# A dense tile's own rows enter its sum through its byte counts instead of a product with the identity

## The chip, the cores and the metric

One core of one Trainium2 chip. The metric is device time in microseconds of one execution of the whole program. TensorE is called PE in the profile (PEld its weight loads), VectorE DVE, ScalarE ACT, GpSimd POOL, SyncE SP.

## What is computed

A graph network of two GIN layers over 6250 nodes and 106,250 edges, then a feed-forward block with eight experts, all with residual sums. The change concerns the neighbour sum of the two GIN layers:

```python
def _gin_conv(x, src, dst, n, W1, b1, gamma, beta, W2, b2):
    agg = jax.ops.segment_sum(x[src], dst, num_segments=n)
    h = x + agg
    h = jax.nn.relu(_batchnorm(h @ W1 + b1, gamma, beta))
    return jax.nn.relu(h @ W2 + b2)
...
h = _batchnorm(x, g0, b0)
h = _gin_conv(h, src, dst, n, W1a, b1a, g1, bt1, W1b, b1b)
h = jax.nn.relu(h)
h = _gin_conv(h, src, dst, n, W2a, b2a, g2, bt2, W2b, b2b)
```

`x + agg` has two terms: the node's own row, and the rows of its neighbours. The kernel multiplies by W1 first, so what is summed is `h @ W1`.

## The kernel before, in words

The 6250 nodes are 50 tiles of 125. The rows `h @ W1` of all of them stay in SBUF (`H2`, called parts in the trace), each as a high and a low float32r part side by side, 512 columns; they are stored to a table in HBM too. The destination tiles are summed in two ways.

**Dense tiles** (the first 30). For a destination tile a matrix of edge counts, 50 source tiles x 125 destinations, is built as bytes (`STAGED`, two buffers, staged_counts in the trace): VectorE makes one-hot windows (L1513, L1515), TensorE multiplies them (`build_pair`, L1072; 13 pairs of windows a tile), ScalarE casts the result from PSUM to bytes (`keep_counts`, L847) and signals `counts_kept`. Each fifth of the bytes (ten source tiles, a block) is then converted to float32r in the one buffer `A32` (counts in the trace), by ScalarE (blocks 0, 2, 4, L880) and VectorE (blocks 1, 3, `lay_counts`, L1571) in the first layer, by ScalarE alone in the second. TensorE multiplies the 50 blocks of counts with the 50 tiles of rows into one PSUM bank (`apply`, L1136). A block of A32 is overwritten for the next tile as soon as its ten products are done (`applied`). After the 50th product one more adds the tile's own rows, through the identity `IDENTR` (ident_parts in the trace, L1141), and signals `summed`. The byte counts of the first layer are stored to HBM (`kept_counts`, by SyncE, L515), and read back in the second layer, where nothing is built.

**Slot tiles** (the other 20). GpSimd gathers 18 x 128 source rows per tile from the table with indirect DMAs (L679, gathered_parts), into a ring of 4 x 3 places, each group of three with a semaphore; TensorE multiplies each gather with a one-hot matrix that VectorE makes nine ahead (L1577) into another bank (`add_slot`, L1152). These have a product with the identity of their own (L1155).

When a tile's sum is complete, VectorE adds its two halves (`add_halves`, L1583), TensorE transposes it (`turn_sum`, L1166), ScalarE adds a bias (L889), VectorE takes its moments (L1589) and SyncE stores it as z (L510). Batch normalisation over all tiles ends the stage.

**The order** is written out by hand. All engines run the same count of steps g = 50 i + h (product h of dense tile i, 1500 steps and 24 more), and at each step do what functions of g say is due: `pairs_due` for the building of a later tile's counts (during tile i those of tile i + 2; tiles 0 and 1 are built before the layer and in its first eleven steps), `slots_due` for the slot products (from step 40 on, about one per four steps). The count block 0 of the next tile is laid at h = 11, block 1 at 21, and so on, block 4 at h = 1 of the tile itself. VectorE adds halves at h = 0, TensorE transposes at h = 6. Each engine works through its own list in order.

Ahead of the first layer's loop TensorE, ScalarE and VectorE go through 25 chunks that make the rows `H2` (VectorE L1501 and L1503 for the parts), with tile 0's counts between them; VectorE's last chunk ends with one more pair of windows. Then ScalarE lays blocks 0, 2 and 4 of tile 0, and VectorE blocks 1 and 3.

Of the kernel before, what the change touches and what calls it, by code (L numbers as in the profile page):

```python
# [21 lines left out]
NODE = 125  # L22
# [107 lines left out]
def build(nc, x, src, dst, srcf, dstf, vecs, w1a, w1b, w2a, w2b, rows, wr, w1s, w2s, b1, w1p, w2p, b2p, out):  # L130
# [10 lines left out]
    with ExitStack() as ctx:  # L141
# [3 lines left out]
        def sem(name):  # L145
            return ctx.enter_context(nc.semaphore(name))
# [48 lines left out]
        def gnn(*shape):  # L195
            return cut(GNN, room(*shape), shape)
# [24 lines left out]
        IOTAL = gnn_as("iota_low", (128, 2), F16, 128)  # L221
        IOTAN = gnn(NODE + 1)[:, 0:NODE]
        IDENTR = gnn_as("ident_parts", (128,), F32R, 128)

# [141 lines left out]
        def by_side(name):  # L366
# [6 lines left out]
        gathered = [[sem(f"gathered{l}_{r}") for r in range(RING)] for l in range(2)]  # L373
        hot_ready, slot_used, windows_hot, built, counts_kept = map(
            sem, ("hot_ready", "slot_used", "windows_hot", "built", "counts_kept"))
        applied, laid_act, laid_dve = map(sem, ("applied", "laid_act", "laid_dve"))
        staged_moved = [sem(f"staged_moved{i}") for i in range(2)]
        summed, sum_ready, sum_turned, z_kept, z_counted, z_out = map(
            by_side, ("summed", "sum_ready", "sum_turned", "z_kept", "z_counted", "z_out"))
        z_in = [sem(f"z_in{i}") for i in range(len(ZPIECE) - 1)]  # L380
# [110 lines left out]
        def _(sp):  # L491
# [15 lines left out]
            for layer in range(2):  # L507
# [5 lines left out]
                def store_counts(tile):  # L513
                    sp.wait_ge(counts_kept, PAIRS * (tile + 1))
                    sp.dma_start(kept_counts[tile], STAGED[tile % 2][:, :, :].rearrange("p h d -> p (h d)"))\  # L515
                        .then_inc(staged_moved[tile % 2], 16)
# [247 lines left out]
        def _(act):  # L764
# [108 lines left out]
            for layer in range(2):  # L873
                def lay_counts(tile, b, layer=layer):
                    act.wait_ge(applied, blocks_applied(layer, tile, b))
                    if layer == 0:
                        act.wait_ge(counts_kept, PAIRS * (tile + 1))
                    else:
                        act.wait_ge(staged_moved[tile % 2], 16 * (DENSE // 2 + tile // 2 + 1))
                    nc.scalar.copy(A32[0:NODE, BH * b:BH * b + BH, :],  # L880
                                   staged_counts(layer, tile)[0:NODE, BH * b:BH * b + BH, :]).then_inc(laid_act, 1)
# [150 lines left out]
        def _(pe):  # L1032
# [68 lines left out]
            for layer in range(2):  # L1101
# [24 lines left out]
                def apply(i, h, layer=layer, rows_ready=rows_ready):  # L1126
# [7 lines left out]
                    elif h % BH == 0:  # L1134
                        pe.wait_ge(laid_dve, dve_laid(layer, i) + DVE_BLOCKS[layer].index(h // BH) + 1)
                    t = nc.tensor.matmul(sum_psum[0][i % 2], A32[0:NODE, h, :], H2[0:NODE, h, :],  # L1136
                                         start=h == 0, stop=False)
                    if h % BH == BH - 1:
                        t.then_inc(applied, 1)
                    if h == TILES - 1:  # L1140
                        nc.tensor.matmul(sum_psum[0][i % 2], IDENTR[0:NODE, 0:NODE], H2[0:NODE, i, :],  # L1141
                                         start=False, stop=True).then_inc(summed[0], 1)

                def add_slot(s, layer=layer):
# [9 lines left out]
                    if k == SLOTS - 1:  # L1154
                        nc.tensor.matmul(sum_psum[1][j % 2], IDENTR[0:NODE, 0:NODE], H2[0:NODE, DENSE + j, :],  # L1155
                                         start=False, stop=True).then_inc(summed[1], 1)

# [179 lines left out]
        def _(dve):  # L1337
# [37 lines left out]
            link(v.tensor_scalar(EXTRA[:, slt], EXTRA[:, slt], ROWNO, None, ALU.add))  # L1375
            dve.wait_ge(const_ready, 3)
            v.tensor_copy(IDENTR[:, :], IDENT[:, :]).then_inc(const_ready, 1)

# [157 lines left out]
            for layer in range(2):  # L1536
# [31 lines left out]
                def lay_counts(tile, b, layer=layer):  # L1568
                    dve.wait_ge(applied, blocks_applied(layer, tile, b))
                    dve.wait_ge(counts_kept, PAIRS * (tile + 1))  # L1570
                    v.tensor_copy(A32[0:NODE, BH * b:BH * b + BH, :],  # L1571
                                  staged_counts(layer, tile)[0:NODE, BH * b:BH * b + BH, :]).then_inc(laid_dve, 1)

                def hot_slot(s, layer=layer):
# [5 lines left out]
                def add_halves(side, n, layer=layer):  # L1580
                    dve.wait_ge(summed[side], TILES_OF[side] * layer + n + 1)
                    wait_count(dve, sum_turned[side], TILES_OF[side] * layer + n)
                    v.tensor_reduce(SUM[side], sum_psum[side][n % 2].rearrange("q (h d) -> q d h", h=2), AX.X, ALU.add)\  # L1583
                        .then_inc(sum_ready[side], 1)
# [7 lines left out]
                if layer == 0:  # L1592
                    dve.wait_ge(h0_staged, KD * CHUNKS)
                else:
                    dve.wait_ge(relu_ready, KD * CHUNKS)
                for b in DVE_BLOCKS[layer]:
                    lay_counts(0, b)
                for s in range(HOTS):
                    hot_slot(s)
                for g in range(STEPS + AFTER):  # L1600
# [9 lines left out]
                    for s in range(slots_due(g), slots_due(g + 1)):  # L1610
                        if s + HOTS < SLOT_TILES * SLOTS:
                            hot_slot(s + HOTS)
                    if h == 14 and i > 0:
                        count(0, i - 1)
# [283 lines left out]
```

## Time and profile before

| | |
|---|---|
| median of 3 runs | 2429.86 us (2429.8, 2429.86, 2432.04) |
| the profiled execution's own time | 2431.66 us |
| its span, first to last instruction | 2429.9 us |
| mean granted TensorE clock | 0.962 |
| TensorE busy | 2226.6 us (92%), 13600 matmuls |
| VectorE busy | 1263.7 us (52%) |
| ScalarE busy | 1229.5 us (51%) |
| GpSimd busy | 1145.7 us (47%) |

How to read the profile: busy time is that of instructions, and matmuls are pipelined, so that a matmul's duration overlaps the next one's; the distance between starts is what it takes of TensorE. A timeline row is start, duration, engine, line, operation, tiles (written <- read), shapes, count of merged instructions, and in brackets the idle time before it and what ended that. A group's row is count, busy us, mean ns of one, idle us before. A wait for several semaphores is put down to the one that the profile takes for the last.

### The profile page before, as it was taken

Reading aid. Unit: us, or ns where it says so; the run is one execution under the profiler, and the core shown is the slowest. Engines: PE = TensorE matmul, PEld = TensorE weight load, DVE = VectorE, ACT = ScalarE, POOL = GpSimd, SP = SyncE. Lnnn points to the kernel's source line nnn. Section 1 sums busy time; section 2 is a strip of 40 time slices with the busy share of each in tenths; the row PEclk is TensorE's granted clock in tenths of the full one; section 3 lists DMA queues with packets and bytes.
Section 4 is the critical chain, followed back from the end, with each engine's and each line's share of the span. In section 5 each row is a group of like instructions: output and inputs, shape, how many; then the busy total and the mean of one; then the engine's idle time right before and its main releaser. Section 6 shows DMA issues by size and latency. Waiting matters only on the chain. (4 is left out here: it accounts for less than half of the span.)

```text
span 2429.9 us, 40706 instructions
## 1 busy us (share of the span) xinstructions
PE 2226.6 (92%) x13600; PEld 1909.5 (79%) x13601; DVE 1263.7 (52%) x2956; ACT 1229.5 (51%) x2160; POOL 1145.7 (47%) x1008
## 2 busy tenths in 40 slices
PE   1789999999989999999997787888999999999997
PEld 1566666666668777777775787887999999999997
DVE  7676676676634333333336464555445454555443
ACT  2676666666634444444433544444544454444443
POOL 2627777777720477777750237761013232323222
PEclk9999999999989999999998578999999999999998
DMA  6368888888875788888869003330033332333222
GB/s 135 106 204 280 265 252 269 261 256 264 261 256 167 241 274 276 271 278 274 271 213 248 2 30 104 91 90 21 21 87 79 78 76 47 78 78 79 45 44 35
DMA packets 188520, 389.22 MB, mean 160 GB/s; under 512 B 30893, under 2 KB 114655, under 8 KB 187528
## 3 DMA queue, kind: packets, MB, share of 16 engines
q0 software_dynamic: 86560, 219.08, 33.1%
q1 hardware_dynamic: 75478, 137.24, 18.2%
q10 hardware_dynamic: 26386, 31.68, 4.1%
q8 instruction: 51, 0.84, 0.1%
q14 instruction: 45, 0.37, 0.1%
HBM read 276.40 MB, written 111.41 MB: 160 GB/s over the span
## 5 line engine op out<-in xcount | busy, mean ns | idle before, releaser
L679 POOL DMA_INDIRECT gathered_parts<-table,gnn x720 | 734.6, 1020 | 419.7 <-issue 182.6
L1136 PE MATMUL PS<-parts,counts 125*125 125x512 f32 x3000 | 906.6, 406 | 4.3 <-DVE parts L1503 2.4
L1136 PEld LDWEIGHTS PS<-parts,counts 125*125 125x125 f32 x3000 | 542.7, 187 | 115.5 <-DVE parts L1503 2.6
L1577 DVE TENSOR_SCALAR slot_hot<-gnn 128x125 fp32r<-128x125 f32 x720 | 218.9, 306 | 384.3 <-PE PS L1152 383.1
L755 POOL DMA_INDIRECT out<-H,TOKEN x104 | 186.1, 1790 | 451.6 <-DVE TOKEN L1833 418.7
L847 ACT CAST staged_counts<-PS 128x500 uint8<-128x500 f32 (+1 forms) x390 | 241.0, 625 | 169.7 <-PE PS L1072 167.2
L996 ACT ACTIVATE FT<-PS,B 128x256 f32<-128x256 f32 x416 | 174.5, 474 | 301.2 <-PE PS L1311 293.0
L1325 PE MATMUL PS<-weight,slot_gelu_parts 128*128 128x256 f32 x2496 | 311.8, 284 | 8.2 <-DVE slot_gelu_parts L1815 8.2
L1325 PEld LDWEIGHTS PS<-weight,slot_gelu_parts 128*128 128x128 f32 x2496 | 302.1, 190 | 10.1 <-DVE slot_gelu_parts L1815 10.1
L1311 PE MATMUL PS<-slot_feat_parts,weight 128*128 128x256 f32 x2496 | 308.2, 283 | 0.5 <-issue 0.5
L1311 PEld LDWEIGHTS PS<-slot_feat_parts,weight 128*128 128x128 f32 x2496 | 303.0, 190 | 1.1 <-issue 1.1
L1152 PE MATMUL PS<-gathered_parts,slot_hot 128*125 128x512 f32 x720 | 293.9, 408 | 7.4 <-DMA gathered_parts<-table,gnn 7.3
L880 ACT CAST counts<-staged_counts 125x1250 fp32r<-125x1250 uint8 x165 | 203.6, 1237 | 101.0 <-PE PS L1136 98.6
L1815 DVE TENSOR_TENSOR slot_gelu_parts<-FT,slot_gelu_parts 128x512 fp32r<-128x512 f32 x208 | 139.2, 694 | 188.6 <-ACT slot_gelu_parts L989 188.6
L1271 PE MATMUL PS<-shared_weight,shared_gelu_parts 128*125 128x256 f32 x1200 | 171.1, 302 | 45.6 <-DVE shared_gelu_parts L1772 42.1
L1271 PEld LDWEIGHTS PS<-shared_weight,shared_gelu_parts 128*125 128x125 f32 x1200 | 159.9, 203 | 54.9 <-issue 36.7
L974 ACT ACTIVATE H<-PS,B 128x250 f32<-128x250 f32 x200 | 83.0, 467 | 188.7 <-PE PS L1256 185.1
L1152 PEld LDWEIGHTS PS<-gathered_parts,slot_hot 128*125 128x125 f32 x720 | 133.8, 186 | 38.3 <-DMA gathered_parts<-table,gnn 12.4
L1072 PE MATMUL PS<-window_hot,low_hot 128*128 128x250 f16 x750 | 152.9, 282 | 2.7 <-DVE window_hot L1515 2.1
L1256 PE MATMUL PS<-shared_feat_parts,shared_weight 128*128 128x250 f32 x1200 | 146.1, 281 | 3.5 <-POOL shared_feat_parts L704 3.0
L1256 PEld LDWEIGHTS PS<-shared_feat_parts,shared_weight 128*128 128x128 f32 x1200 | 143.6, 191 | 4.0 <-issue 3.7
L880 ACT CAST counts<-restaged_counts 125x1250 fp32r<-125x1250 uint8 x75 | 92.4, 1238 | 93.1 <-PE PS L1136 92.7
(230 smaller groups left out, 2501.3 us busy)
## 6 DMA issues: line engine op xcount, KB each, us to landing
kept_counts<-staged_counts SPq DMA_DIRECT2D x30, 781.2 KB, 5.6
table<-parts SPq DMA_DIRECT2D x50, 448.0 KB
slots<-gnn ACTq DMA_DIRECT2D x54, 265.0 KB, 5.4
H<-slots SPq DMA_DIRECT2D x51, 265.0 KB, 2.8
z<-gnn SPq DMA_DIRECT2D x100, 125.0 KB, 3.9
restaged_counts<-kept_counts SPq DMA_DIRECT2D x15, 781.2 KB, 6.9
staged_counts<-kept_counts SPq DMA_DIRECT2D x15, 781.2 KB, 6.8
gathered_parts<-table,gnn POOLq DMA_INDIRECT x720, 4.5
```

The costliest lines, as they stand in the source:

```text
L679: nc.gpsimd.indirect_dma_start(out=GATHERED[:, q % RING, s % PER, :].bitcast(F32), out_offset=None, in_=tables[layer], in_offset=bass.Indi ...
L755: nc.gpsimd.indirect_dma_start(out=out, out_offset=bass.IndirectOffsetOnAxis(ap=TOKEN[:, h:h + 1], axis=0), in_=SLOTOUT[:, h, :], in_offse ...
L847: nc.scalar.copy(STAGED[tile % 2][:, :, 2 * WIN * p:2 * WIN * p + wide * WIN].rearrange("q h (w d) -> q h w d", d=WIN), count_psum[pair % ...
L880: nc.scalar.copy(A32[0:NODE, BH * b:BH * b + BH, :], staged_counts(layer, tile)[0:NODE, BH * b:BH * b + BH, :]).then_inc(laid_act, 1)
L996: nc.scalar.activation(GELU_ALL[:, f, :], slot_hidden_psum[f], ACT.Gelu, bias=B1[:, ds(e + 1, 1), f]).then_inc(slot_gelu, 1)
L1136: t = nc.tensor.matmul(sum_psum[0][i % 2], A32[0:NODE, h, :], H2[0:NODE, h, :], start=h == 0, stop=False)
L1152: nc.tensor.matmul(sum_psum[1][j % 2], HOT[:, n % HOTS, 0:NODE], GATHERED[:, q % RING, s % PER, :], start=k == 0, stop=False).then_inc(slo ...
L1256: t = nc.tensor.matmul(hidden_psum[f], W1S[wp][:, k, f * 128:(f + 1) * 128], SHARED_FEAT[:, xp, k, :], start=k == 0 and n == 0, stop=k == ...
L1271: t = nc.tensor.matmul(ffn_psum[:, ds(c % 2, 1), i, :], SHARED_GELU[:, xp, f, i * NODE:(i + 1) * NODE], W2S[wp][:, f:f + 1, :], start=f == ...
L1311: t = nc.tensor.matmul(slot_hidden_psum[f], W1X[q][wp][:, k, f * 128:(f + 1) * 128], SLOTFEAT[:, xp, k, :], start=k == 0 and n == 0, stop= ...
L1325: t = nc.tensor.matmul(slot_ffn_psum[:, h, :], SLOTGELU[:, xp, f, h * 128:(h + 1) * 128], W2X[q][wp][:, f, :], start=f == 0 and n == 0, st ...
L1577: v.tensor_scalar(HOT[:, n % HOTS, 0:NODE], IOTAN, DREL[:, s:s + 1], None, ALU.is_equal)\
```

## The change

The identity is kept as bytes too (`IDENT8`). Before a dense tile's counts are laid, and before they are stored, VectorE adds it to the block of the tile's own nodes in the byte counts (`add_selves`, a new semaphore `selves_added`). ScalarE's and VectorE's `lay_counts` and SyncE's `store_counts` wait for it as well as for `counts_kept`. The product with the identity at L1141 goes, and `add_halves` of a dense tile waits for the last count product's `applied`. In VectorE's order the add for tile 0 stands in front of its first `lay_counts`; that of tile t > 0 comes two steps after the step by which the tile's counts are due: at h = 2 of tile t - 1, for tile 1 at step 13. In the second layer nothing is added, since the bytes read back hold it. The slot tiles keep their product.

```diff
+        IDENT8 = gnn_as("ident_counts", (128,), U8, 32)
         IDENTR = gnn_as("ident_parts", (128,), F32R, 128)
...
                 def store_counts(tile):
                     sp.wait_ge(counts_kept, PAIRS * (tile + 1))
+                    sp.wait_ge(selves_added, tile + 1)
...
                     if layer == 0:
                         act.wait_ge(counts_kept, PAIRS * (tile + 1))
+                        act.wait_ge(selves_added, tile + 1)
...
                     t = nc.tensor.matmul(sum_psum[0][i % 2], A32[0:NODE, h, :], H2[0:NODE, h, :],
-                                         start=h == 0, stop=False)
+                                         start=h == 0, stop=h == TILES - 1)
                     if h % BH == BH - 1:
                         t.then_inc(applied, 1)
-                    if h == TILES - 1:
-                        nc.tensor.matmul(sum_psum[0][i % 2], IDENTR[0:NODE, 0:NODE], H2[0:NODE, i, :],
-                                         start=False, stop=True).then_inc(summed[0], 1)
...
             dve.wait_ge(const_ready, 3)
+            link(v.tensor_copy(IDENT8[:, :], IDENT[:, :]))
             v.tensor_copy(IDENTR[:, :], IDENT[:, :]).then_inc(const_ready, 1)
...
                 def lay_counts(tile, b, layer=layer):
                     dve.wait_ge(applied, blocks_applied(layer, tile, b))
                     dve.wait_ge(counts_kept, PAIRS * (tile + 1))
+                    dve.wait_ge(selves_added, tile + 1)
...
+                def add_selves(tile):
+                    dve.wait_ge(counts_kept, PAIRS * (tile + 1))
+                    own = STAGED[tile % 2][0:NODE, tile, :]
+                    v.tensor_tensor(own, own, IDENT8[0:NODE, 0:NODE], ALU.add).then_inc(selves_added, 1)
...
                 def add_halves(side, n, layer=layer):
-                    dve.wait_ge(summed[side], TILES_OF[side] * layer + n + 1)
+                    if side == 0:
+                        dve.wait_ge(applied, blocks_applied(layer, n + 1, BLOCKS - 1))
+                    else:
+                        dve.wait_ge(summed_slots, SLOT_TILES * layer + n + 1)
...
+                if layer == 0:
+                    add_selves(0)
                 for b in DVE_BLOCKS[layer]:
                     lay_counts(0, b)
...
                         if s + HOTS < SLOT_TILES * SLOTS:
                             hot_slot(s + HOTS)
+                    if layer == 0:
+                        for tile in range(max(1, pairs_due(g - 3) // PAIRS), pairs_due(g - 2) // PAIRS):
+                            add_selves(tile)
```

## Rows read from the trace of the kernel before

**Rows 1.** Windows: length, PE, PEld, DVE, ACT, POOL busy (count), PEclk, DMA share.

```profile
156.00:702.00 546.00, 543.53 (x2720) 379.85 (x2721) 370.95 (x965) 351.58 (x563) 392.94 (x360) 1.00 0.84 259
806.00:1272.00 466.00, 458.30 (x2006) 362.94 (x2007) 160.35 (x505) 212.74 (x247) 341.68 (x360) 1.00 0.83 268
```

**Rows 2.** Waits (total us, times, longest): first layer, two rows; second layer, two.

```profile
POOL gathered_parts L679 <- PE PS L1152: 53.4, 80, 1.8
PE PS L1152 <- DMA gathered_parts<-table,gnn: 0.8, 2, 0.4
...
POOL gathered_parts L679 <- issue: 97.5, 320, 0.3
POOL gathered_parts L679 <- PE PS L1152: 11.9, 39, 0.3
```

**Rows 3.** Timeline of GpSimd (start us, us), second layer; landing of its last gathers.

```profile
811.03 0.95 POOL L679 DMA_INDIRECT gathered_parts<-table,gnn  x1 [118.48 <-DMA table<-parts]
...
1261.19 0.94 POOL L679 DMA_INDIRECT gathered_parts<-table,gnn  x1 [0.31 <-issue]
...
DMA to landing us min/median/max: 3.5/3.8/4.5
```

**Rows 4.** Line L1152, second layer: its waits; timeline; L1141 from 1174 us (min/median/max).

```profile
  DMA gathered_parts<-table,gnn: 17.2, 17
...
1174.19 0.50 PE L1152 MATMUL PS<-gathered_parts,slot_hot 128*125 128x512 f32 x1 [0.80 <-DMA gathered_parts<-table,gnn]
...
1267.40 0.39 PE L1152 MATMUL PS<-gathered_parts,slot_hot 128*125 128x512 f32 x1
...
L1141 PE MATMUL PS<-parts,ident_parts x7: 392/394/400, 1179.7 to 1272.2; 125*125 125x512 f32 x7
```

**Rows 5.** Products with the identity: the group, then timeline in both layers.

```profile
L1141 PE MATMUL PS<-parts,ident_parts 125*125 125x512 f32 x60 | 23.7, 395 | 0.0
...
177.75 0.40 PE L1141 MATMUL PS<-parts,ident_parts 125*125 125x512 f32 x1
177.99 0.29 PE L1072 MATMUL PS<-window_hot,low_hot 128*128 128x250 f16 x1
...
884.47 0.40 PE L1141 MATMUL PS<-parts,ident_parts 125*125 125x512 f32 x1
884.70 0.40 PE L1152 MATMUL PS<-gathered_parts,slot_hot 128*125 128x512 f32 x1
```

**Rows 6.** Timeline at the start of the first layer: ScalarE, VectorE, TensorE.

```profile
155.05 3.51 ACT L880 CAST counts<-staged_counts 125x1250 fp32r<-125x1250 uint8 x3
158.46 7.83 ACT L847 CAST staged_counts<-PS 128x500 uint8<-128x500 f32 x15
...
157.18 1.52 DVE L1571 CAST counts<-staged_counts 125x1250 fp32r<-125x1250 uint8 x2
...
156.43 0.47 PE L1136 MATMUL PS<-parts,counts 125*125 125x512 f32 x1 [2.35 <-DVE parts L1503]
...
175.77 0.50 PE L1152 MATMUL PS<-gathered_parts,slot_hot 128*125 128x512 f32 x1 [0.45 <-DMA gathered_parts<-table,gnn]
```

**Rows 7.** VectorE groups, first layer; window behind the idle; VectorE waiting for x.

```profile
L1577 DVE TENSOR_SCALAR slot_hot<-gnn 128x125 fp32r<-128x125 f32 x360 | 106.8, 299 | 96.2 <-PE PS L1152 95.3
L1513 DVE TENSOR_TENSOR low_hot<-lows,iota_low 128x512 f16<-128x512 f16 x173 | 73.3, 424 | 66.7 <-PE PS L1072 64.5
...
158.00:160.00 2.00, 1.58 (x8) 0.66 (x6) 2.00 (x9) 2.00 (x5) 0.00 (x0) 0.50 1.02 368
...
10.78 2.71 DVE L1447 BATCH_NORM_STATS2 LNSTAT<-X  x8 [4.88 <-DMA X<-in_x]
```

**Rows 8.** Timeline of ScalarE and VectorE at one tile's end, first layer.

```profile
325.33 0.44 ACT L847 CAST staged_counts<-PS 128x250 uint8<-128x250 f32 x1 [0.66 <-PE PS L1072]
330.28 1.23 ACT L880 CAST counts<-staged_counts 125x1250 fp32r<-125x1250 uint8 x1
...
327.41 0.35 DVE L1577 TENSOR_SCALAR slot_hot<-gnn 128x125 fp32r<-128x125 f32 x1 [0.16 <-PE PS L1152]
```

More of the change, by code:

```diff
@@ L373, in build @@
         gathered = [[sem(f"gathered{l}_{r}") for r in range(RING)] for l in range(2)]
-        hot_ready, slot_used, windows_hot, built, counts_kept = map(
-            sem, ("hot_ready", "slot_used", "windows_hot", "built", "counts_kept"))
+        hot_ready, slot_used, windows_hot, built, counts_kept, selves_added = map(
+            sem, ("hot_ready", "slot_used", "windows_hot", "built", "counts_kept", "selves_added"))
         applied, laid_act, laid_dve = map(sem, ("applied", "laid_act", "laid_dve"))
         staged_moved = [sem(f"staged_moved{i}") for i in range(2)]
-        summed, sum_ready, sum_turned, z_kept, z_counted, z_out = map(
-            by_side, ("summed", "sum_ready", "sum_turned", "z_kept", "z_counted", "z_out"))
+        summed_slots = sem("summed_slots")
+        sum_ready, sum_turned, z_kept, z_counted, z_out = map(
+            by_side, ("sum_ready", "sum_turned", "z_kept", "z_counted", "z_out"))
         z_in = [sem(f"z_in{i}") for i in range(len(ZPIECE) - 1)]
@@ L1155, in add_slot @@
                         nc.tensor.matmul(sum_psum[1][j % 2], IDENTR[0:NODE, 0:NODE], H2[0:NODE, DENSE + j, :],
-                                         start=False, stop=True).then_inc(summed[1], 1)
+                                         start=False, stop=True).then_inc(summed_slots, 1)
                 turns = [TILES_OF[side] * layer for side in range(2)]
```

## Prediction

> **What bounds the kernel now.** The change touches the two graph layers, so I read those two stretches alone: the time windows first, then who waits for whom, then the order in time. In both, TensorE is the full engine: 543.5 of 546 us in the first layer and 458.3 of 466 us in the second, at full granted clock, while VectorE has 371 and 160 us of work [rows 1]. That alone would make every removed matmul worth its full slot. The waits tell the layers apart. In the first layer GpSimd, which issues the gathers for the slot tiles, waits 53.4 us for TensorE to free ring places, and TensorE waits 0.8 us for gathers [rows 2]. In the second layer no count building stands between the products, TensorE goes through its slots faster, and GpSimd's waits for TensorE are 39 of 0.3 us each, no longer than its plain "issue" gaps (97.5 us over 320) [rows 2]: it issues without a pause. From 811.03 to 1261.19 us it starts 360 gathers, 450.16 / 359 = 1.254 us apart [rows 3]. TensorE cannot pass that pace, and it already meets it: TensorE's matmul and weight-load queues together waited 17.2 us in 17 places for gathers there [rows 4]. So the first layer is bound by TensorE, the second by the gather issue with TensorE just behind it.
>
> **What is removed.** 60 products of a dense tile's own rows with the identity, 30 per layer [rows 5]; those of the slot tiles stay. A matmul's duration (395 ns) overlaps its neighbours, so the price is the distance of starts: 177.75 to 177.99 and 884.47 to 884.70 us, 0.235 us [rows 5]. Offered: 30 x 0.235 = 7.0 us per layer, 14.1 in all. No weight load adds to it, since these run beside the matmul before. By the Trainium skill (TensorE: Matmul & The Clock Gate, section "Wait — 56ns, not 53.3ns?") a matmul of 512 columns at the full clock starts 215.7 ns after the one before; that would make it 6.5 us per layer and the whole sum below -6.4. The distances here are 0.23 to 0.24 us, so the rule comes out a little low for this kernel, and I go by the rows.
>
> **First layer.** All 30 products lie behind one another on the engine that is full: -7.0 us. Gathers follow, as GpSimd waits for TensorE there.
>
> **The start of the first layer.** This is where the change puts something on the path. Tile 0's first count block could be laid by ScalarE as soon as tile 0's counts were in place: it starts at 155.05 us, and TensorE's first product follows at 156.43 [rows 6]. (The row names VectorE's row parts as the releaser; but that product asks only for the first two tiles' rows, made long before, and for this block: the lay's 3.51 / 3 = 1.17 us end at 156.2.) Now the block waits for VectorE's add, which stands in VectorE's order behind the last row parts and the last window pair, that is where L1571 starts now, at 157.18 [rows 6]. The add itself appears in no row. Bounds: a one-source operation over the same 125 columns takes 0.299 us, a two-source one over 512 columns 0.424 [rows 7]. I take 0.30, the same width. So the block starts at about 157.5 instead of 155.05: +2.45 us. It all reaches TensorE, because from there ScalarE is the bound: three lays and fifteen count casts without a gap until 166.3 [rows 6], which the count products wait for. Part comes back: TensorE's two waits for gathers in this layer, 0.8 us together [rows 2], come early (the first at 175.77 [rows 6]), and the change doesn't delay the issue of those gathers; arriving later, TensorE finds them landed: -0.8. Net +1.6. Bounds: 0 if other slack takes it; +4 if the longer idle (4.8 us instead of 2.35) also lengthens the half clock. The granted clock was 0.50 between 158 and 160 us (the level of 1.2 GHz), just after the present idle [rows 7]; another 3 us of products at that level would cost 1.5 if TensorE were the bound in them. It is not (ScalarE is), so I take 0 for it.
>
> **Thirty adds and their waits.** They cost 30 x 0.30 = 9 us of VectorE, which had 546 - 371 = 175 us free in that layer [rows 1]. Each stands at step 2 of the tile before, behind that tile's sum of halves, and waits for ScalarE's last cast of the tile. Take the tile at 325 us: that cast runs 325.33 to 325.77; VectorE is then still busy and comes to step 2 only around its slot mask at 327.41; ScalarE's first lay of the new counts starts at 330.28 [rows 8]. So the add finds its counts ready and is done some 2.5 us before the first reader; behind it on VectorE are slot masks and windows, made nine and four places ahead. For tile 1 the order is tighter (the add stands at step 13, ScalarE's lay at step 11): ScalarE may wait about 0.5 us there, but after a run of casts that are then several places ahead. I cost it at 0. If this cover were gone, one late add delays ScalarE, then count casts, then TensorE by the same amount. On SyncE the store of the counts waits for the add too, 1 to 2 us later, ahead of a z store whose buffer is wanted a tile later: 0. The sum of halves now waits for the last product's own signal, which comes when the identity's product would have started: 0. In the second layer the counts come back with the selves in them: no add, no wait. The extra conversion of the identity to bytes (0.2 us, near the start) lies ahead of VectorE's 4.88 us of waiting for x [rows 7]: 0.
>
> **Second layer.** 7.0 us are offered, but the last gather starts at 1261.19 whatever TensorE does. It lands 3.8 (median) to 4.5 us later, at 1265.0 to 1265.7 [rows 3]; TensorE took its group at 1267.40 [rows 4]. So at most 1.7 to 2.4 us can be caught up, and 0.235 for the last identity product behind it, at 1272.2 [rows 4]. The other reading of the same limit: TensorE was last held for long by a gather at 1174.19, and only the seven identity products after it [rows 4] can shorten what follows, 7 x 0.235 = 1.6. What goes before is turned into longer waits at L1152. I take -1.6; bounds 0 (a late landing near the end) and -2.6 (all of the lead).
>
> **Sum.** -7.0 + 1.6 - 1.6 = -7.0 us. The profiled execution took 2431.66 us (span 2429.93): it would become 2424.7. The median of the runs shown is 2429.86, 1.8 us lower; the forecast against it is 2422.9, -0.29%. A measurement of this kernel can tell about 0.2%, 4.9 us, from no change, so this stands only just outside it.
>
> **Rivals.**
> 1. The full price: both layers pay 7.0 and the start is hidden: -12 to -14 us, 2416 to 2418. For it: TensorE's busy share in the second layer. Against: GpSimd's gapless issue. It would need the gathers themselves to come faster. 10%.
> 2. The mechanism is as said, but the start takes more: +4 there and nothing from the second layer leaves -3, 2427; late landings or a clock dip elsewhere (the three runs shown already differ by 2.2 us) could take it to zero. 25%.
> 3. Slower: the new wait on VectorE. If at each tile VectorE came to the add before ScalarE's last cast, it would stand there with the windows and slot masks queued behind it, and TensorE would miss them. Per tile it must cost TensorE more than (7.0 + 4.9) / 29 = 0.41 us, beyond the slack of those places, to make the whole slower by 0.2%; with 0.5 us it is 2422.9 + 14.5 = 2437. For it: VectorE waits often for TensorE in this layer, so it follows closely. Against: at 325 us it comes 1.6 us after the cast ends, and masks and windows are made ahead. 5%.
> 4. The change does not remove what it says, or a removed product was hidden in waits of the first layer too: then about -1, 2429. TensorE's waits of 0.8 us there speak against it. 2%.
>
> **How the numbers follow.** My case has 58%; its own range, from the bounds above, is about 2420 to 2426. Faster by over 0.2% (below 2425.0) are rival 1, nine tenths of my case and a part of rival 2: 0.67. Within 0.2%: the rest of my case, most of rival 2, rival 4: 0.27. Slower: 0.06, rival 3 and a little of the spread. The range reaches down into rival 1 and up through rival 2, 2417 to 2428.5, leaving out some 2 in 10.
>
> **What would show it.** In the changed trace: no ident product at the dense tiles; L1136's first product near 158.9 us instead of 156.43; the first layer's last product about 5.4 us earlier than now; the second layer from its first product to its last shorter by only 1 to 2.5 us; GpSimd still 1.25 us per gather there, its last one as long after its first as now; and L1152's waits for gathers up from 17 to about 22 us. The prediction is wrong if the second layer shortens by 5 us or more, if the first product is not late, or if new waits for the add show at ScalarE's lays.

## The result, and the profile after

The changed kernel takes 2417.09 us (median of 7 executions, 2415.66 to 2422.71) against 2429.86 us for the kernel before (7 executions beside them, 2422.46 to 2434.68): a ratio of 0.9949, 95% interval 0.9933 to 0.9966, or 12.8 us less. The forecast of 2422.9 had the sign; its range, from 2417 up, held the result by 0.1 us, at a gain 1.8 times the one forecast. The profiled execution took 2415.66 us (span 2413.9); that of before took 2431.66.

The windows of the two layers in the changed kernel, in the columns of [rows 1]:

```profile
158.00:699.00 541.00, 539.65 (x2703) 376.95 (x2702) 370.57 (x991) 351.39 (x564) 387.12 (x360) 1.00 0.84 260
800.00:1264.00 464.00, 455.39 (x1977) 359.62 (x1978) 160.36 (x505) 212.62 (x246) 340.82 (x360) 0.99 0.84 269
```

Both windows are shorter than those of [rows 1], and neither balance has moved: TensorE is full in the first layer, and GpSimd has the same 341 us in the second. Where the time went is read better from the first and last start of the products with the count blocks, which frame each layer. Per kernel: number, min/median/max in ns, first to last start; first layer, then second. The kernel before:

```profile
L1136 PE MATMUL PS<-parts,counts x1500: 387/397/770, 156.4 to 704.3; 125*125 125x512 f32 x188
L1136 PE MATMUL PS<-parts,counts x1500: 387/394/482, 806.4 to 1272.0; 125*125 125x512 f32 x188
```

and the changed one:

```profile
L1140 PE MATMUL PS<-parts,counts x1500: 387/397/772, 157.7 to 698.2; 125*125 125x512 f32 x188
L1140 PE MATMUL PS<-parts,counts x1500: 387/395/632, 800.4 to 1264.1; 125*125 125x512 f32 x188
```

The first layer's products begin 1.2 us later and end 6.1 us earlier. The second layer's products went from 806.4 to 1272.0 us; now they go from 800.4 to 1264.1, so 7.9 us have been won up to there. Of the other 8 us between the two profiled executions (16.0 in all) 7.6 come in the short stage behind, the last product with its reload of z and x, which the change doesn't touch. More on that below.

The start of the first layer, in order of time: ScalarE, VectorE, TensorE.

```profile
156.28 3.51 ACT L884 CAST counts<-staged_counts 125x1250 fp32r<-125x1250 uint8 x3 [2.63 <-DVE staged_counts L1580]
168.63 1.24 ACT L884 CAST counts<-staged_counts 125x1250 fp32r<-125x1250 uint8 x1 [0.89 <-DVE staged_counts L1580]
...
155.89 0.28 DVE L1580 TENSOR_TENSOR staged_counts<-staged_counts,ident_counts 125x125 uint8<-125x125 uint8 x1
156.31 1.53 DVE L1574 CAST counts<-staged_counts 125x1250 fp32r<-125x1250 uint8 x2
...
157.66 0.76 PE L1140 MATMUL PS<-parts,counts 125*125 125x512 f32 x1 [4.88 <-ACT counts L884]
```

This is the new wait at the start: ScalarE stood 2.63 us for the first add, and TensorE's idle in front of its first product went from 2.35 us [rows 6] to 4.88, with ScalarE's lay now named as what ended it. The second wait of ScalarE, 0.89 us, is tile 1's. The changed kernel has no third: its waits for the adds are 3.5 us in 2 places. All adds together, one group:

```profile
L1580 DVE TENSOR_TENSOR staged_counts<-staged_counts,ident_counts 125x125 uint8<-125x125 uint8 x30 | 8.5, 282 | 0.0
```

The second layer, GpSimd's first and last gather, then (from the waits) what GpSimd waited for, and what the slot products at L1153 waited for:

```profile
804.86 0.94 POOL L682 DMA_INDIRECT gathered_parts<-table,gnn  x1 [118.18 <-DMA table<-parts]
1254.09 0.95 POOL L682 DMA_INDIRECT gathered_parts<-table,gnn  x1 [0.30 <-issue]
...
POOL gathered_parts L682 <- issue: 99.6, 327, 0.3
POOL gathered_parts L682 <- PE PS L1153: 9.7, 32, 0.3
...
  DMA gathered_parts<-table,gnn: 20.4, 24
```

449.23 / 359 = 1.251 us per gather, against 1.254 in [rows 3]: the cap has not moved. TensorE's waits for gathers rose from 17.2 us [rows 4] to 20.4.

### The profile page after: what moved, and what is told of

Read it like the earlier page. It is cut to its first block, busy times and chain, and to the rows that moved or that the text cites. A ratio compares the mean times of both kernels' runs of the same rounds, so it can differ in the third digit from the quotient of the medians.

```text
span 2413.9 us, 40648 instructions
## 1 busy us (share of the span) xinstructions
PE 2212.8 (92%) x13540; PEld 1898.7 (79%) x13541; DVE 1267.0 (52%) x2987; ACT 1228.9 (51%) x2160; POOL 1138.4 (47%) x1008
## 4 chain that ended last, share of the span: by engine, by line
PE 62%; DMA 6%; POOL 5%; issue 5%; DVE 4%; SPq 1%; ACT 1%; DVEq 0%; ACTq 0%; POOLq 0%
PE PS L1140 18%; PE PS L1326 12%; PE PS L1312 10%; PE PS L1153 5%; PE PS L1272 4%; POOL gathered_parts L682 4%; PE PS L1257 3%; DMA gathered_parts<-table,gnn 3%; PE PS L1076 2%; PE PS L1191 2%; PE PS L1200 2%; PE PS L1234 2%; POOL slots L731 1%; DMA slots<-TMP,POS 1%; PE PS L1046 1%
## 5 line engine op out<-in xcount | busy, mean ns | idle before, releaser
L1153 PE MATMUL PS<-gathered_parts,slot_hot 128*125 128x512 f32 x720 | 294.5, 409 | 7.5 <-DMA gathered_parts<-table,gnn 7.4
L1153 PEld LDWEIGHTS PS<-gathered_parts,slot_hot 128*125 128x125 f32 x720 | 134.2, 186 | 38.7 <-DMA gathered_parts<-table,gnn 12.9
```

What stands on the lines that cost most here:

```text
L1153: nc.tensor.matmul(sum_psum[1][j % 2], HOT[:, n % HOTS, 0:NODE], GATHERED[:, q % RING, s % PER, :], start=k == 0, stop=False).then_inc(slo ...
```

## The experiments

Two things had to be told apart: what an identity product is worth in each layer, and what the late start costs. The sizes are small beside the spread of a run, so beside each total stands the length of the stage in its profile. "First layer" is, from here on, from the start of the last of the 200 products that make the rows (L1082 in the kernel before, 3.1 us ahead of its first count product) to the start of the last count product, so that the start is in it; "second layer" is from the first count product to the last. The last tile's identity product stood behind its last count product, so 29 of the 30 lie in each stretch, 6.8 us at 0.235.

**The same two kernels again.** No edit. Two repeats of each, on two chips.

> The changed kernel itself, unaltered. Theory A (the change is worth about 8 us up to the end of the second layer's sums; the other 8 us between the two profiled executions came in the stage behind it, which reads z and x back from HBM and differs from execution to execution whatever the kernel): ratio to the kernel before 0.995 to 0.998, and in a new profile the stage from the first to the last of VectorE's takes of the last product lasts anything between 58 and 70 us. Theory B (the change itself shortens that stage): ratio 0.993 to 0.995 and the stage again near 60 us.

> The kernel before itself, unaltered. Ratio 1.000 under both theories. Theory A: its profile shows the stage of the last product somewhere between 58 and 70 us, not tied to the 67.4 us of the first profile. Theory B: again near 67 us, longer than in every profile of the changed kernel.

> The changed kernel once more, for the spread between executions. From the end of the chunks to the last count product of the first layer 546.2 us to 0.2, second layer 463.5 to 466 us, stage of the last product anywhere in 63 to 74 us; ratio 0.995 to 0.997.

> The kernel before once more. From the end of the chunks to the last count product of the first layer 551.0 us to 0.3, second layer 465 to 466 us, the first gather near 9 us, stage of the last product anywhere in 63 to 74 us; ratio 1.000.

Against the runs of the kernel before on their own chip: the changed kernel 0.9963 [0.9950, 0.9975] and 0.9959 [0.9944, 0.9974], medians 2419.63 and 2418.6 us; the kernel before 0.9997 [0.9985, 1.0008] and 0.9993 [0.9983, 1.0004]. The mean of the three ratios of the changed kernel is 0.9957, so the change is worth 10.4 us rather than 12.8. The profiles give these stage lengths (us; the front is from the first to the last of the products that make the rows, the last product from its first matmul to VectorE's last take of it, the rest from there to the end):

```
                        before, again, third     after, again, third
front                   61.9   61.9   60.2       60.5   58.9   60.4
first layer             551.0  551.1  552.8      546.2  546.2  546.6
between the layers      102.1  102.1  103.3      102.2  102.2  102.9
second layer            465.6  465.4  465.6      463.7  465.6  466.4
last product            71.3   73.3   66.7       63.7   70.0   67.1
the rest                1076.1 1076.9 1073.6     1075.7 1077.5 1076.6
```

Only the first layer separates the two kernels clearly: 551.6 against 546.3, 5.3 us. The kernel before's third value, 552.8, and the changed kernel's 466.4 lie outside what was expected of them. The first of these has a cause in its trace: TensorE there waited 2.3 us for one gather, where the first profile has 0.4 at most [rows 2]; the changed kernel's three profiles have no such wait in that layer. Without that execution the difference is 4.8.

```profile
PE PS L1152 <- DMA gathered_parts<-table,gnn: 2.6, 2, 2.3
```

The front goes with the granted clock. Two windows of it in before, then two in after:

```profile
99.00:103.00 4.00, 3.32 (x8) 2.69 (x9) 1.13 (x2) 0.05 (x1) 3.75 (x4) 0.57 0.61 186
130.00:134.00 4.00, 4.00 (x15) 3.23 (x15) 1.39 (x3) 1.98 (x6) 0.00 (x0) 0.57 0.28 87
...
99.00:103.00 4.00, 3.19 (x15) 2.83 (x16) 1.83 (x3) 1.95 (x5) 3.75 (x4) 1.00 0.57 177
128.00:132.00 4.00, 4.00 (x15) 3.14 (x14) 0.35 (x1) 1.59 (x3) 0.00 (x0) 0.57 0.41 123
```

In all fourteen profiles of this document the front takes 61.9 us where the clock fell twice in it (three profiles, one of them of a changed kernel, with thirty products added to its first layer), 60.2 to 60.6 where it fell once (eight) and 58.9 where it didn't (three). So its 1.4 us between the two kernels go with the clock of the executions that happened to be profiled.

The last product doesn't separate the kernels either: it goes from 63.7 to 73.3 us with the same instructions, and the values of the two kernels overlap. The 8 us that it gave between the first two profiles are mostly spread between executions. Over all fourteen profiles VectorE's takes last 62.8 to 69.4 us in the four of the kernel before and its variant, and 59.8 to 70.4 in the ten of the changed kernel and its variants. The row that shows it is VectorE's take of the last product, in before, before's third profile, after, and after's second:

```profile
L1646 DVE TENSOR_TENSOR TMP<-PS,ROWS x25: 676/683/692, 1286.4 to 1353.8; 125x512 f32<-125x512 f32 x25
```

```profile
L1646 DVE TENSOR_TENSOR TMP<-PS,ROWS x25: 677/684/692, 1287.4 to 1350.2; 125x512 f32<-125x512 f32 x25
```

```profile
L1662 DVE TENSOR_TENSOR TMP<-PS,ROWS x25: 676/682/693, 1278.5 to 1338.3; 125x512 f32<-125x512 f32 x25
```

```profile
L1662 DVE TENSOR_TENSOR TMP<-PS,ROWS x25: 676/684/694, 1278.0 to 1344.2; 125x512 f32<-125x512 f32 x25
```

The same 25 operations of the same 683 ns take 67.4 and 62.8 us in one kernel, 59.8 and 66.2 in the other. More than half of what differs between the first two profiles is the reload of x landing later; the reads of x that VectorE waited for, before and after, were:

```profile
DVE TMP L1646 <- DMA X<-in_x: 10.6, 3, 5.3
```

```profile
DVE TMP L1662 <- DMA X<-in_x: 6.0, 3, 3.6
```

The second layer doesn't get shorter beyond its spread, but TensorE's waits for gathers in it do get longer: 17.2, 16.3 and 13.9 us in the kernel before, 20.4, 24.1 and 32.1 in the changed one (both of TensorE's queues together, as in [rows 4]). On the mean that is 9.7 us more, in the place of the 6.8 that were removed.

**Thirty products added back, in one layer at a time.** They are the identity products of before, started afresh and overwritten by the tile's sum, so they cost TensorE their slots and nothing else depends on them. One kernel has them in the first layer, as shown, the other in the second (layer == 1).

```diff
+ if h == 0 and layer == 0:
+     nc.tensor.matmul(sum_psum[0][i % 2], IDENTR[0:NODE, 0:NODE], H2[0:NODE, i, :],
+                      start=True, stop=True)
```

> The changed kernel with one additional product with the identity ahead of each dense tile of the first layer, whose result the first count product overwrites. Theory A (TensorE is the bound of the first layer): its span from first to last count product grows by 30 x 0.235 = 7.0 us. Rival (some of it hidden by waits there): by less than 5 us.

> The changed kernel with one additional product with the identity ahead of each dense tile of the second layer, whose result the first count product overwrites: 30 x 0.235 = 7.0 us of TensorE. Theory A (the second layer goes at the pace of the gather issue): its span from first to last count product grows by 1.5 to 2.5 us only, back to the 465.6 us of the kernel before. Rival (TensorE is the bound there): by 7 us.

In the first layer: 2430.87 us, ratio 1.0003 [0.9991, 1.0014]. In the second: 2427.76 us, 0.9991 [0.9980, 1.0003]. The count products of the first layer with the thirty in the first, and of the second layer with the thirty in the second:

```profile
L1143 PE MATMUL PS<-parts,counts x1500: 387/397/772, 159.5 to 706.5; 125*125 125x512 f32 x188
```

```profile
L1143 PE MATMUL PS<-parts,counts x1500: 387/394/628, 798.3 to 1263.0; 125*125 125x512 f32 x188
```

The first layer grows from 540.6 (first product to last) to 547.0 us, and by 6.9 us with its start: 30 times 0.23, the full price. The second takes 464.7 us, inside the 463.7 to 466.4 that the changed kernel has without them, and TensorE's waits for gathers there are down to 12.6 us: thirty more products cost its second layer nothing that shows beside a spread of 2.7 us, where TensorE as the bound would have made it 7. But the second kernel's median is 8.1 us above the changed kernel's on the same chip (2419.63), and its profile doesn't show where: the profiled execution took 2422.48 us, 5.3 below its kernel's median, and nothing records where the others spent more. The profile settles the layer; it doesn't account for the total.

**Fewer gathers in the second layer.** If GpSimd's issue hides the products there, the full price must come back once the issue is lighter. Both kernels were run with the last gather of each group of three left out in the second layer, and the product reading another place of the ring, so a third of the second layer's gathers is missing from the work and its sums differ.

```diff
+ if layer == 1 and s % PER == PER - 1:
+     continue
...
- pe.wait_ge(gathered[layer][q % RING], 16 * PER * (q // RING + 1))
+ pe.wait_ge(gathered[layer][q % RING], 16 * (PER - layer) * (q // RING + 1))
```

> The kernel before with every third gather of the second layer left out (its product reads the second place's rows again, so those sums are not the reference's). GpSimd then issues 240 gathers there, in about 300 us if it never waited. Theory A: TensorE alone sets the layer, its span falls from 465.6 us to what its products need, about 455 to 460 us, and its waits for gathers vanish. Rival (waits for gathers are stray late landings only): falls by the waits alone as well, but then the changed kernel with the same cut is less than 3 us shorter.

> The changed kernel with the same third of the second layer's gathers left out (sums not the reference's there). Theory A: with the gathers no longer in the way the 30 removed products are worth their 7.0 us: first to last count product of the second layer 6.5 to 7.5 us shorter than in the kernel before with the same cut, against 1.9 us between the two uncut ones.

One execution each: 2428.5 and 2416.21 us. The count products of the second layer, before then after, each with GpSimd's waits for TensorE in that layer:

```profile
L1138 PE MATMUL PS<-parts,counts x1500: 386/395/482, 805.0 to 1261.6; 125*125 125x512 f32 x188
...
POOL gathered_parts L681 <- PE PS L1154: 172.7, 115, 3.1
```

```profile
L1142 PE MATMUL PS<-parts,counts x1500: 387/394/481, 799.1 to 1249.0; 125*125 125x512 f32 x188
...
POOL gathered_parts L684 <- PE PS L1155: 166.4, 116, 3.1
```

GpSimd now waits 173 and 166 us for TensorE instead of 12 and 10, so TensorE is the bound, and the layers take 456.6 and 449.9 us: 6.6 apart, close to the 6.8 that the 29 products in that stretch offer. With all gathers in place the same edit is worth 465.5 minus 465.2 (means of three). The gather issue is what swallows the rest. (The totals are not to be set beside those of the whole kernels: the rest behind the last product takes 1087.6 and 1088.6 us here, some 11 more than above; it works on other values than theirs, and why it takes longer isn't known.)

**The start.** Three kernels. In the first, tile 0 keeps its identity product, and its add moves behind ScalarE's first lay and VectorE's nine slot masks, so nothing waits for it at the start:

```diff
- act.wait_ge(selves_added, tile + 1)
+ if tile:
+     act.wait_ge(selves_added, tile + 1)
...
-     start=h == 0, stop=h == TILES - 1)
+     start=h == 0, stop=h == TILES - 1 and not (layer == 0 and i == 0))
+ if layer == 0 and i == 0 and h == TILES - 1:
+     t = nc.tensor.matmul(sum_psum[0][i % 2], IDENTR[0:NODE, 0:NODE], H2[0:NODE, i, :],
+                          start=False, stop=True)
...
- dve.wait_ge(selves_added, tile + 1)
+ if tile or layer:
+     dve.wait_ge(selves_added, tile + 1)
...
+ if layer == 0:
+     dve.wait_ge(laid_act, 1)
+     add_selves(0)
```

> The changed kernel, but tile 0 of the first layer gets its own rows by a product with the identity as before, and its bytes get the add only later, for the second layer's use. ScalarE and VectorE lay tile 0's counts without waiting for the add. Theory A (the wait for the add delays the first product by 2.5 us, of which some 1.6 us last): first count product about 2.4 us earlier against the end of the chunks before it, end of the first layer 1.2 to 2 us earlier, total 1 to 2 us less than the changed kernel. Rival (the start's delay is swallowed by later slack): first product earlier, end of the layer the same to 0.3 us.

2423.39 us, 0.9977 [0.9966, 0.9988]; first layer 545.62 us against 546.3. The first product did start 2.5 us earlier, yet only 0.7 us of that was left at the layer's end (0.9 with its own 0.235 us product counted). That is less than the 1.2 to 2 us expected, and more than the rival's 0.3; the total is 3.8 us above the changed kernel's on the same chip, though this layer is shorter. Its trace shows the takers: ScalarE waits longer for tile 1's add, and TensorE then for ScalarE's cast, 1.04 us; and GpSimd's first gather is held, and TensorE waits 0.96 us for the first gathered rows.

```profile
166.50 1.24 ACT L885 CAST counts<-staged_counts 125x1250 fp32r<-125x1250 uint8 x1 [1.83 <-DVE staged_counts L1585]
...
168.41 0.39 PE L1077 MATMUL PS<-window_hot,low_hot 128*128 128x250 f16 x2 [1.04 <-ACT staged_counts L850]
...
175.86 0.50 PE L1157 MATMUL PS<-gathered_parts,slot_hot 128*125 128x512 f32 x1 [0.96 <-DMA gathered_parts<-table,gnn]
...
159.66 9.30 POOL L682 DMA_INDIRECT gathered_parts<-table,gnn  x1 [51.91 <-DMA table<-parts]
```

A gather takes GpSimd some 0.95 us to issue; this one took 9.30. VectorE has no gap from before its start until 168.0 us. So two more kernels moved the nine slot masks, with the add where the change has it, and with the add moved as above:

```diff
- for s in range(HOTS):
-     hot_slot(s)
...
+ if g == 26:
+     for s in range(HOTS):
+         hot_slot(s)
```

> The changed kernel, but VectorE makes the first nine slot masks of each layer at step 26 instead of ahead of step 0. In the traces so far the first gather of the first layer takes 1.0 to 1.4 us where VectorE stands idle in the first microseconds behind it, and 8.8 to 9.3 us where VectorE works without a gap until 169 us (the kernel before, and the one with tile 0's product). Theory: VectorE's gapless work holds up that gather. Here VectorE has less of it: first gather again near 1.3 us, and from the first count product to step 70 the same time or up to 0.5 us less than in the changed kernel; total the same to 0.1%.

> Tile 0's own rows by a product with the identity as in the kernel before, and the nine slot masks at step 26. Theory: with 1.8 us less of VectorE's work ahead of the windows, VectorE comes to wait for TensorE soon after its start, so the first gather takes under 3 us instead of 9.3, and the 2.5 us of the earlier start reach the end of the layer: last count product about 2 us earlier against the end of the chunks than in the changed kernel (546.2 us there). Rival: the gather is held for another reason; then again near 9 us, and 545.6 us as without the move of the masks.

Masks alone: 2420.92 us, 0.9966 [0.9953, 0.9979], first layer 546.03 us: as the change. Both: 2419.2 us, 0.9967 [0.9951, 0.9984], first layer 543.53 us. There the first gather was let through:

```profile
159.41 1.15 POOL L682 DMA_INDIRECT gathered_parts<-table,gnn  x1 [51.82 <-DMA table<-parts]
...
160.30 0.43 DVE L1519 TENSOR_TENSOR low_hot<-lows,iota_low 128x512 f16<-128x512 f16 x1 [0.33 <-PE PS L1077]
```

With the masks moved, making tile 0 wait for its add costs 546.03 - 543.53 = 2.5 us of the layer (one profile each): all of the late start reaches the layer's end there, and it can be had back, but only with the masks out of the way. Their move did two things at once. The gather went through, and TensorE's 0.96 us for the first gathered rows are gone; VectorE also came earlier to tile 1's add, ScalarE's wait for it fell from 1.83 to 0.90 us, and TensorE's 1.04 us for the cast became 0.2. Of the 2.1 us between 545.63 and 543.53 the held gather explains about half, by these waits. In the total, 0.9967 and 0.9966 can't be told from the change's 0.9957: no version here is shown to beat the change.

**The adds later.** Each add of tiles 2 to 29 moved from step 2 of a tile to its step 12, ten steps after its place in the change, to see how much cover they have.

```diff
- for tile in range(max(1, pairs_due(g - 3) // PAIRS), pairs_due(g - 2) // PAIRS):
+ if g == 13:
+     add_selves(1)
+ for tile in range(max(2, pairs_due(g - 13) // PAIRS), pairs_due(g - 12) // PAIRS):
```

> The changed kernel with the adds of tiles 2 to 29 at step 12 instead of step 2, behind ScalarE's place for the first lay of the new counts (step 11), so that ScalarE must wait for each. Theory A (the add at step 2 has some 2.5 us of cover and costs nothing): with it gone ScalarE waits up to 1 us in each of 28 tiles, but TensorE's count products are built three banks ahead, so the first layer grows by 0 to 10 us. If it doesn't grow at all, the add's place is not critical even without the cover.

One execution, 2424.73 us; the first layer 546.31 us, as in the change. ScalarE's waits for the adds and the count products of the first layer:

```profile
ACT counts L884 <- DVE staged_counts L1580: 10.9, 18, 2.6
...
L1140 PE MATMUL PS<-parts,counts x1500: 387/397/772, 157.6 to 698.3; 125*125 125x512 f32 x188
```

The wait that I priced at nothing now exists in 16 more places, 7.4 us of it, and TensorE doesn't lose any. The 2.5 us that I had read off one tile were the cover in front of ScalarE's lay; behind the lay there is more, as the layer stays as long with that cover used up. The total of a single execution shows nothing here.

## Why the prediction was right, and where its sizes were off

**What bounds each layer** was right: the same thirty products are worth 7 us in the first layer and nothing measurable in the second, and 6.6 us in the second once a third of the gathers is gone. [Rows 2, 3] had told this apart with TensorE at a similar share in both [rows 1].

**The price, 0.235 us a product**, held. In the first layer the lead over before grows by it from tile to tile, and thirty products put back cost 6.9 us with the start. By the Trainium skill (TensorE: Matmul & The Clock Gate, section "Wait — 56ns, not 53.3ns?") with its 215.7 ns it would have been 6.5.

**The start**: predicted +2.45 us of idle, seen +2.53 (2.35 to 4.88). The add took 0.282 us instead of 0.30. The first product stood at 157.66 and not near 158.9, because this execution reached that place 1.3 us earlier; measured from the last product that makes the rows it is 5.59 us against 3.07. The bound of +4 asked whether the longer idle would also lengthen the half clock. It did: in before the half clock is over at 161.0 us, in after it goes on to 162.3, and the eight profiles with the late start all have it longer than the six others.

```profile
161.00:162.30 1.30, 1.30 (x9) 0.80 (x9) 1.30 (x4) 1.23 (x4) 1.09 (x1) 1.00 0.10 38
...
161.00:162.30 1.30, 1.30 (x7) 0.80 (x5) 0.79 (x2) 1.13 (x3) 1.00 (x2) 0.50 0.00 0
```

The 0 that I took for it was nearly right: the first ten count products take 7.5 us in after, 7.2 in before, and 7.05 in before's third profile, where the clock didn't fall there.

**The part that comes back**, predicted as 0.8 us of gather waits, is right: TensorE's waits for gathers in the first layer, 0.8 us in before, are gone. In the reason one thing was wrong. I wrote that the gathers' issue would not change. It did: the second gather of before starts at 170.32 us, that of after at 162.01. Net, start and products made the first layer 5.3 us shorter (means of three); forecast: 7.0 - 1.6 = 5.4. That the two agree to 0.1 is luck: the first two pairs give 4.8 and 5.0, and the third owes its 6.2 to that wait of 2.3 us. With 6.8 us offered in that stretch the start cost about 2 us rather than 1.6.

**The adds and their waits at nothing**: right. The waits are in two places, at the start and the 0.89 us at tile 1 (predicted about 0.5; TensorE has no wait for ScalarE's casts in that layer, so it was free as predicted). By the letter, "new waits for the add show at ScalarE's lays" was named as a sign of a wrong prediction, though the same text had foretold these two; none came in the tiles behind. The rival that made it slower needed 0.41 us a tile of TensorE's time; even with the adds ten steps later TensorE lost none.

**The second layer**: predicted -1.6 us with bounds 0 and -2.6. The first pair of profiles gives -1.9, the means of three -0.3 (465.5 and 465.2), with single values of the changed kernel 2.7 us apart. The mechanism stands: the pace is 1.251 us, and the waits for gathers grew to 20.4 us in the first profile and 25.5 on the mean, forecast about 22. The term isn't shown: 0.3 us can't be told from nothing here. Its bounds held, but its size was read off one execution's last gathers, and where the last of them lands against the last products changes by as much from one execution to the next.

**The rival of the full price** would have given 2416 to 2418, and the median, 2417.09, lies right there. By the total alone one would take it as confirmed. The stages of the profiled executions refute it: the second layer didn't shorten by 7, and the start wasn't hidden. So the range held the result partly by luck, as the two layers show only 5.6 us of it.

**What stays open** is the rest of the total. The two layers account for 5.6 us by the means of three profiles; timing says 10.4. The front (1.4 us less on the mean) and the last product (3.5 less on the mean, within a spread of 6 to 7) bring the sum to 10.5, and the other two stages of the table take 1.0 us of it back (the profiled executions differ by 9.9 on the mean); but neither is shown to belong to the change: the front follows the clock, the last product's values overlap, and no line of either is edited. Other totals too move by more than their stages: with thirty products back the median is 8.1 us above the change in the second layer, whose length stays, and in the first the ratio of 1.0003 is 11 us above the change's 0.9957, for 6.9 us of stage. Something outside the two layers may answer to small shifts in them; no run here tests it. Which stage does, in the executions that aren't profiled, isn't known.

## What to carry to other kernels

A product is worth the distance between starts, times how many of them lie where TensorE is what others wait for; ask this stage by stage, from what the feeding engine waits for and not from TensorE's busy share. When work moves to an engine with time to spare, its first instance is the one to look at: nothing is ahead of it to hide the wait, and of the other twenty-nine TensorE noticed none. And a total that agrees with a forecast, or with a rival, settles no mechanism when a stage that nobody touched varies by as much as the whole effect.

## What the runs showed of the hardware

**A gather held back by an unbroken train on VectorE.** The first gather of the first layer takes GpSimd 8.8 to 9.3 us in the kernel before (four profiles, the one with fewer gathers among them) and in the kernel with tile 0's product and its masks in place, and 1.0 to 1.4 us in the nine profiles of all others. Before and after:

```profile
161.21 8.81 POOL L679 DMA_INDIRECT gathered_parts<-table,gnn  x1 [53.38 <-DMA table<-parts]
170.32 0.95 POOL L679 DMA_INDIRECT gathered_parts<-table,gnn  x1 [0.30 <-issue]
```

```profile
160.41 1.30 POOL L682 DMA_INDIRECT gathered_parts<-table,gnn  x1 [52.45 <-DMA table<-parts]
162.01 1.33 POOL L682 DMA_INDIRECT gathered_parts<-table,gnn  x1 [0.30 <-issue]
```

In before, VectorE works without a gap until 169.1 us, where its first idle begins; the held gather ends at 170.02, which is that moment and the 0.95 us of a plain issue. At 169.1 a cast of VectorE's ends too (`lay_counts`, L1571). In all five held gathers the end less 0.95 us is the end of that cast; in four an idle of 0.1 to 0.8 us begins there, in before's third profile (cast from 166.39 to 167.20, gather's end 168.11) VectorE goes on without one. In after, the late products leave it short of window sums and it pauses inside the gather's first microsecond or so:

```profile
161.51 0.43 DVE L1515 TENSOR_TENSOR low_hot<-lows,iota_low 128x512 f16<-128x512 f16 x1 [0.72 <-PE PS L1076]
```

With the masks moved, a gap of 0.3 us was enough. The Trainium skill (SBUF — State Buffer, section "Who interferes with whom") says that VectorE and GpSimd share a port pair through an exclusive lock, that only some VectorE instructions take it (those in a two-port mode, and those with two SBUF inputs against a GpSimd instruction that reads SBUF), and that whoever comes second is blocked for the whole of the other's instruction. The trace agrees in kind and not in size: a single instruction of VectorE here lasts at most 0.8 us, and the gather was held for 7.9 us (8.81 less 0.95). A lock that passes from one instruction of a train to the next would fit, but that is argued and not shown: which instructions hold the gather, and whether a gap or the cast's end lets it go, was not tried.

**Half clock behind some waits, and not behind longer ones.** In the changed kernel's second layer TensorE once waited 1.75 us for a gather, and its granted clock then fell to the lower of its two levels, 1.2 GHz:

```profile
840.93 0.50 PE L1153 MATMUL PS<-gathered_parts,slot_hot 128*125 128x512 f32 x1 [1.75 <-DMA gathered_parts<-table,gnn]
...
842.00:845.00 3.00, 3.00 (x9) 2.31 (x8) 0.29 (x1) 0.93 (x1) 2.09 (x4) 0.50 0.77 229
```

Behind the layer's first products the kernel before and its variant have no such fall in four profiles; the changed kernel and its variants have one in six of ten. The length of the wait alone doesn't decide it: idle stretches of 1.98 us (before) and 3.12 us (the changed kernel's third profile, at 822 us) drew none. Nor does the fall show in the layer's length: the third profile, without it, has the longest second layer of the changed kernel, 466.4 us.

**The reload of z and x** moves the same 15.42 MB in 8987 packets in both kernels, over a stage of 63.7 to 73.3 us. What sets its length from one execution to the next wasn't found.
